# Attention and mixture-of-experts layer: the last turns of the first stage written as one list per engine, its turns in another order and one turn less deep

## What was changed

Five things are changed in the first stage; the second stage is as before.

- On every engine the steps of a turn stand in another order. The TensorE steps of the router (`norm2T`, `router`, `rank`) run four turns behind the input instead of five, `project` three instead of four, `queries` and `keys` in the same turn as the input. `DEEP` stays 6.
- The PSUM banks are dealt out anew to the steps, and the waits that guard them follow.
- The six emptying turns are replaced on each engine by one straight list of steps, in which `project(31)` stands ahead of `norm2T(30)`.
- In these lists the weight work of the second stage's first tile (`unit_high`, `unit_low`) and the loads of its first rows stand at other places.
- On TensorE, `free=False` leaves out the wait for the bank inside a step; the list states the waits that are needed ahead of it.

```diff
-        b_xT, b_q, b_k, b_v = bank[5], bank[1], bank[0], bank[6]
-        b_max, b_pv = (bank[7], bank[3]), (bank[4], bank[4])
-        b_heads, b_full, b_wo = bank[3], bank[7], bank[1]
-        b_n2T, b_router, b_rank = bank[0], bank[2], bank[5]
+        b_xT, b_q, b_k, b_v = bank[0], bank[1], bank[0], bank[4]
+        b_max, b_pv = (bank[7], bank[2]), (bank[2], bank[5])
+        b_heads, b_full, b_wo = bank[1], bank[6], bank[4]
+        b_n2T, b_router, b_rank = bank[1], bank[0], bank[3]
...
@@ TensorE
             def turn(t_):
-                maxT(t_ - 2, 0)
-                score_products(t_ - 2, 1)
-                shifted_products(t_ - 2, 0)
-                norm2T(t_ - 5)
-                queries(t_ - 1)
-                router(t_ - 5)
-                maxT(t_ - 2, 1)
-                keys(t_ - 1)
-                shifted_products(t_ - 2, 1)
-                o_heads(t_ - 3)
-                project(t_ - 4)
-                attend(t_ - 2, 0, 0)
-                attend(t_ - 2, 0, 1)
                 score_products(t_ - 1, 0)
+                values(t_ - 1)
+                attend(t_ - 2, 1, 0)
                 inputsT(t_)
-                values(t_ - 1)
-                rank(t_ - 5)
                 o_full(t_ - 3)
-                attend(t_ - 2, 1, 0)
+                norm2T(t_ - 4)
                 attend(t_ - 2, 1, 1)
+                maxT(t_ - 1, 0)
+                score_products(t_ - 1, 1)
+                shifted_products(t_ - 1, 0)
+                router(t_ - 4)
+                queries(t_)
+                project(t_ - 3)
+                maxT(t_ - 1, 1)
+                keys(t_)
+                shifted_products(t_ - 1, 1)
+                o_heads(t_ - 2)
+                attend(t_ - 1, 0, 0)
+                attend(t_ - 1, 0, 1)
+                rank(t_ - 4)
...
             with pe.Fori(FIRST, PAIRS) as n:
                 turn(n)
-            for n in range(PAIRS, PAIRS + DEEP):
-                turn(n)
+
+            need(pe, "k_ready", 128)
+            need(pe, "o_ready", 30)
+            need(pe, "oT_ready0", 31)
+            need(pe, "next_row_done", 28)
+            score_products(31, 0, free=False)
...
+            attend(31, 1, 1, free=False)
+            need(pe, "raw_logits_out", 29)
+            router(29, free=False)
+            need(pe, "xnT_ready", 30)
+            o_heads(31, free=False)
+            need(pe, "exp_done1", 127)
+            o_full(31, free=False)
+            need(pe, "max_done1", 128)
+            rank(28, free=False)
+            need(pe, "x1_done", 31)
+            project(31, free=False)
+            need(pe, "o_ready", 32)
+            norm2T(30, free=False)
+            need(pe, "next_row_done", 29)
+            rank(29, free=False)
+            need(pe, "raw_logits_out", 30)
+            router(30, free=False)
+            need(pe, "next_row_done", 30)
+            rank(30, free=False)
+            need(pe, "xnT_ready", 31)
+            norm2T(31, free=False)
+            need(pe, "raw_logits_out", 31)
+            router(31, free=False)
+            need(pe, "next_row_done", 31)
+            rank(31, free=False)
@@ VectorE
-            for n in range(PAIRS, PAIRS + DEEP):
-                turn(n)
-                if n == LOWS_AT:
-                    for u in range(UNITS):
-                        unit_low(0, 0, u)
...
+            residual(31)
+            picked_of(29)
+            stats2_of(31, 0)
+            stats2_of(31, 1)
+            aggr2_of(31, 0)
+            aggr2_of(31, 1)
+            for u in range(UNITS):
+                unit_low(0, 0, u)
+            row_of_of(29)
...
+            picked_of(31)
+            part_sum_of(31)
+            top_sum_of(31)
+            row_of_of(31)
+            inv_top_of(31)
+            pick_rows_of(31)
```

More of the change, by code:

```diff
@@ L354, in _ @@
                 turn(n)
-            for n in range(PAIRS, PAIRS + DEEP):
[L357 to L361, removed]
-                turn(n)
+            sp.wait_ge(s["tags_stored"], 16 * TAG_PIECES)
+            sp.wait_ge(s["shared_stored"], 16 * AHEAD)
+            for tile in range(AHEAD):
+                load_rows(tile, tile, True)
+            store_x1(27)
+            load_ctx(31)
+            store_shared(27)
+            store_x1(28)
+            load_x_again(29)
+            store_shared(28)
+            store_x1(29)
+            load_x_again(30)
+            store_shared(29)
+            store_x1(30)
+            load_x_again(31)
+            store_shared(30)
+            store_x1(31)
+            store_shared(31)
             sp.wait_ge(s["shared_stored"], 16 * PAIRS)
@@ L470, in _ @@
                 turn(n)
-            for n in range(PAIRS, PAIRS + DEEP):
-                turn(n)
+            scatter(26, 0)
+            scatter(26, 1)
+            scatter(26, 2)
+            scatter(26, 3)
+            var2_of(28)
+            rstd2_of(28)
+            fill_tokens(27)
+            norm2_apply(28, 0)
+            scatter(27, 0)
+            scatter(27, 1)
+            scatter(27, 2)
+            scatter(27, 3)
+            norm2_apply(28, 1)
+            fill_tokens(28)
+            var2_of(29)
+            rstd2_of(29)
+            norm2_apply(29, 0)
+            norm2_apply(29, 1)
+            fill_tokens(29)
+            fill_tokens(30)
+            fill_tokens(31)
+            var2_of(30)
+            rstd2_of(30)
+            norm2_apply(30, 0)
+            norm2_apply(30, 1)
+            scatter(28, 0)
+            scatter(28, 1)
+            var2_of(31)
+            rstd2_of(31)
+            norm2_apply(31, 0)
+            norm2_apply(31, 1)
+            scatter(28, 2)
+            scatter(28, 3)
             for p in range(PAIRS - LAST, PAIRS):
@@ L623, in turn @@
                 top_exp(t_ - 4)
+                k_out(t_, 0, 0)
+                k_out(t_, 0, 1)
+                k_out(t_, 1, 0)
+                k_out(t_, 1, 1)
+                oT_out(t_ - 1, 0)
+                fill_rows(t_ - 4)
+                exps(t_ - 1, 1, 0)
+                exps(t_ - 1, 1, 1)
+                exps(t_ - 1, 1, 2)
             act.wait_ge(s["consts_loaded"], 16 * N_CONSTS)
@@ L636, in _ @@
                 turn(n)
-            for n in range(PAIRS, PAIRS + DEEP):
-                turn(n)
-                if n == HIGHS_AT:
-                    for u in range(UNITS):
-                        unit_high(0, 0, u, 1)
+            exps(30, 1, 3)
+            o_fullT_out(29)
+            oT_out(30, 1)
+            v_out(31)
+            exps(31, 0, 0)
+            exps(31, 0, 1)
+            exps(31, 0, 2)
+            exps(31, 0, 3)
+            xn2T_out(28)
+            o_fullT_out(30)
+            fill_rows(28)
+            oT_out(31, 0)
+            exps(31, 1, 0)
+            exps(31, 1, 1)
+            exps(31, 1, 2)
+            exps(31, 1, 3)
+            logits_out(28)
+            fill_rows(29)
+            xn2T_out(29)
+            oT_out(31, 1)
+            logits_out(29)
+            top_exp(28)
+            o_fullT_out(31)
+            for u in range(UNITS):
+                unit_high(0, 0, u, 1)
+            fill_rows(30)
+            xn2T_out(30)
+            top_exp(29)
+            logits_out(30)
+            top_exp(30)
+            fill_rows(31)
+            xn2T_out(31)
+            logits_out(31)
+            top_exp(31)
             def unit_silu(tile, u):
@@ L916, in turn @@
                 max_of(t_ - 2, 1, 3)
+                top_of(t_ - 5)
                 stats1_of(t_, 0)
+                residual(t_ - 4)
                 q_less_max(t_ - 2, 1)
+                index_of(t_ - 5)
+                stats2_of(t_ - 4, 0)
                 stats1_of(t_, 1)
-                top_of(t_ - 5)
                 less_top_of(t_ - 5)
-                index_of(t_ - 5)
                 index_f_of(t_ - 5)
+                aggr2_of(t_ - 4, 0)
+                picks_of(t_ - 5)
                 exp_sum_of(t_ - 5)
-                picks_of(t_ - 5)
+                picked_of(t_ - 5)
+                part_sum_of(t_ - 5)
                 aggr1_of(t_, 0)
+                stats2_of(t_ - 4, 1)
                 aggr1_of(t_, 1)
-                part_sum_of(t_ - 5)
                 inv_sum_of(t_ - 3)
-                picked_of(t_ - 5)
+                aggr2_of(t_ - 4, 1)
+                normalise(t_ - 3)
+                row_of_of(t_ - 5)
+                next_row_of(t_ - 5)
                 top_sum_of(t_ - 5)
-                normalise(t_ - 3)
-                residual(t_ - 4)
+                pick_rows_of(t_ - 5)
                 inv_top_of(t_ - 5)
[L935 to L938, removed]
                 norm1_apply(t_, 0)
+                rows_f_of(t_ - 5)
+                rows_i_of(t_ - 5)
+                weights_of(t_ - 5)
                 norm1_apply(t_, 1)
+                max_of(t_ - 1, 0, 0)
+                max_of(t_ - 1, 0, 1)
+                max_of(t_ - 1, 0, 2)
+                max_of(t_ - 1, 0, 3)
             for h in range(2):
@@ L973, in _ @@
                 turn(n)
```

(262 more changed lines are left out.)

190 lines of the change are left out of this document (77 added, 113 removed).

## What the kernel has to compute

```python
x = x + attention(layernorm(x), ctx, ctx)          # softmax(q k / sqrt(8)) v, then Wo
h = layernorm(x)
out = swiglu(h, shared_gate_up, shared_down)
probs = softmax(h @ gate_weight.T)
top_p, sel = top_k(probs, 2); top_p /= sum(top_p) + 1e-8
for e in range(8):
    out = out + cw[..., e:e+1] * swiglu(h, experts_gate_up[e], experts_down[e])
x = x + out
```

## Where the time went without the edit

| what | value |
|---|---|
| time, median of 3 runs (lowest to highest) | 1433.63 us (1432.16 to 1435.66) |
| the profiled execution: its own time, and its span | 1436.77 us, 1434.9 us |
| busy in the span: PE, DVE, ACT, POOL | 94%, 68%, 56%, 40% |
| PE busy and granted clock, 100 to 200 us | 94.96 of 100 us, 1.00 |
| the same, 440 to 460 us | 6.26 of 20 us, 0.52 |
| the same, 460 to 480 us | 8.14 of 20 us, 0.54 |
| the same, 560 to 1400 us | 840.00 of 840 us, 1.00 |
| first transposes of the second stage (PE), first up product | 467.53 us, 472.83 us |

### Profiler output for the unedited kernel

The page is one execution under the profiler, slowest core; times in us unless marked ns, Lnnn a source line. Parts: engine busy times, 40 slices in busy tenths (PEclk is TensorE's granted clock), DMA queues, the critical chain, the costliest instruction groups (busy, mean ns, idle before and its releaser), DMA issues.

```text
span 1434.9 us, 45969 instructions
## 1 busy us (share of the span) xinstructions
PE 1350.5 (94%) x14507; PEld 1262.4 (88%) x14508; DVE 979.8 (68%) x2643; ACT 808.9 (56%) x1772; POOL 576.9 (40%) x565
## 2 busy tenths in 40 slices
PE   5889999999984899999999999999999999999996
PEld 4667777777763799999999999999999999999996
DVE  4678888888874666666666666666666666666663
ACT  3667777777772455555555555555555555555552
POOL 0156665566655333333333333333333333333333
PEclk9999999999995899999999999999999999999998
DMA  1143333322221455555555555555555555554552
GB/s 41 39 133 105 116 105 81 81 76 72 76 74 49 111 122 152 137 144 142 137 141 139 137 139 137 125 135 134 136 136 138 139 139 137 139 137 117 143 134 40
DMA packets 152771, 165.61 MB, mean 115 GB/s; under 512 B 21919, under 2 KB 124058, under 8 KB 152730
## 3 DMA queue, kind: packets, MB, share of 16 engines
q1 hardware_dynamic: 118970, 143.03, 32.9%
q0 software_dynamic: 33760, 22.04, 11.4%
HBM read 132.48 MB, written 32.60 MB: 115 GB/s over the span
## 4 chain that ended last, share of the span: by engine, by line
PE 66%; issue 1%; DVE 1%; POOLq 0%; POOL 0%; ACT 0%; ACTq 0%; DVEq 0%
PE bank L1055 65%; PE bank L1371 2%; POOLq L79 0%; DVE w_tile L898 0%; POOL xn L426 0%; DVE past L998 0%; DVE past L994 0%; DVE skip_f L999 0%; DVE expert_f L996 0%; POOL rstd L417 0%; DVE hidden_unit L1007 0%; PE bank L1284 0%; ACT silu_unit L647 0%; DVE hidden_unit L1010 0%; ACTq L79 0%
## 5 line engine op out<-in xcount | busy, mean ns | idle before, releaser
L487 POOL DMA_INDIRECT out_rows<-weighted,rows_in x206 | 332.5, 1614 | 621.9 <-DVE weighted L1022 569.1
L1055 PE MATMUL bank<-x_high,w_tile 128*128 128x256 f32 x3090 | 570.0, 286 | 5.8 <-DVE x_low L1015 4.6
L1055 PEld LDWEIGHTS bank<-x_high,w_tile 128*128 128x128 f32 x3090 | 481.7, 192 | 6.5 <-issue 6.5
L1055 PE MATMUL bank<-x_low,w_tile 128*128 128x256 f32 x1545 | 437.7, 283 | 0.0
L1055 PE MATMUL bank<-down_weights,hidden_unit 128*128 x3296 | 384.9, 275 | 1.7 <-DVE hidden_unit L1010 1.7
L1055 PEld LDWEIGHTS bank<-down_weights,hidden_unit 128*128 128x128 f32 x3296 | 377.2, 192 | 1.9 <-issue 1.9
L1007 DVE TENSOR_TENSOR hidden_unit<-bank,silu_unit 128x512 f32<-128x512 f32 x309 | 213.7, 692 | 149.9 <-ACT silu_unit L647 134.3
L1055 PEld LDWEIGHTS bank<-x_low,w_tile 128*128 128x128 f32 x1545 | 296.6, 192 | 0.0
L647 ACT ACTIVATE silu_unit<-bank 128x512 f32<-128x512 f32 x309 | 184.6, 597 | 174.6 <-PE bank L1055 174.3
L898 DVE TENSOR_TENSOR w_tile<-raw_tile,w_tile 128x512 fp32r<-128x512 f32 (+1 forms) x412 | 266.3, 647 | 4.1 <-ACT w_tile L598 3.9
L598 ACT ACTIVATE w_tile<-raw_tile 128x512 fp32r<-128x512 f32 (+1 forms) x412 | 244.9, 595 | 4.8 <-DMA raw_tile<-in_up_weights 2.7
(11 more groups left out here) (122 smaller groups left out, 1247.7 us busy)
## 6 DMA issues: line engine op xcount, KB each, us to landing
raw_tile<-in_up_weights SPq DMA_DIRECT2D x103, 512.0 KB, 3.7
raw_tile<-in_up_weights SPq DMA_DIRECT2D x103, 448.0 KB, 4.3
rows_in<-routed_rows SPq DMA_DIRECT2D x103, 130.0 KB, 2.2
x_in<-in_x SPq DMA_DIRECT2D x32, 128.0 KB, 2.3
x_again<-in_x SPq DMA_DIRECT2D x32, 128.0 KB
out_rows<-x SPq DMA_DIRECT2D x32, 128.0 KB, 2.1
routed_rows<-xn SPq DMA_DIRECT2D x32, 128.0 KB
down_weights<-in_down_weights SPq DMA_DIRECT2D x9, 448.0 KB
```

The costliest lines, as they stand in the source:

```text
L487: pool.indirect_dma_start(out[:, :], bass.IndirectOffsetOnAxis(rows_in[slot][:, half, AT_TOKEN:].bitcast(I32), 0), weighted[n][half][:], N ...
L1055: return pe.matmul(o_, l_, r_, start=start, stop=stop)
```

## Forecast, written ahead of the run

TensorE was taken to bound both stages, but order, not work, to bind at the first stage's end. From 1433.6 us, 9 us (fill and drain) and 3 us (loop) came off: 1421.6, say 1422 us, range 1406 to 1437.

## Timing with the edit

New time over old: 0.9939, so faster.

The changed kernel takes 1426.03 us (median of 5 runs, 1425.07 to 1426.51) against 1435.66 us of the kernel before in the same session: a ratio of 0.9939, 95% interval 0.9924 to 0.9954, so 0.6% faster.

A forecast was written before the change was run, and what follows sets the result against it.

The forecast's parts named there:

- 9 us won where the first stage empties: End of the first stage, with fill: earlier project(31), weight low parts moved, one pipeline step less; together about 9 us.
- 3 us won in the looped turns: The 25 looped turns: only TensorE's gaps, at most 16 us, can be won; a fifth expected, 3 us.
- That order binds at the end of the stage, and not work: End of the first stage: project(31) waits behind norm2T of pair 30, at 452.62 though its transposes run at 443.74.
- That the projection of pair 31 runs 7 us earlier: TensorE's list at the stage's end: project(31) put first could run near 446, some 7 us earlier.
- That the chain from there to the norm's transposes moves along and gets 2 us longer, for router steps on VectorE: project(31) to norm2T(31): the 7 us chain moves along, less about 2 us for VectorE's router steps of pairs 28 and 29.
- That the low parts of the first weight tile, put ahead of the last pair's row numbers, give 2 us: VectorE at the stage's end: 2.45 us of work ahead of row_of(31) goes into an earlier gap, winning 2 us.
- Perhaps 2 us more from a pipeline one step less deep, in fill and drain: First stage's fill and drain: one pipeline step less in each gives perhaps 2 us more.
- That a looped turn gets 0.12 us shorter: Looped turns of 12.75 us: shorter distances between producer and consumer win gaps, 3 us over 25 turns.
- a fifth of the gaps: Looped turns: of TensorE's gaps, 0.63 us a turn and at most 16 us in all, a fifth is won, 3 us.
- The strongest way to the other side: Looped turns: TensorE waits 0.8 us more in each, 20 us, giving 1445 us; chance of slower 0.14.

## Looking back

### Why the prediction was right in the total and wrong in the loop

The forecast was 1422 us, made of 9 us won where the first stage empties and 3 us won in the looped turns. Measured were 1426.03 us, against 1435.66 us before, at a ratio of 0.9939 (0.9924 to 0.9954).

**The main cause** is that the work of the last pair comes through the emptying pipeline sooner, and what made it so is above all the straight lists, one per engine, that replace the emptying turns. From the input transposes of pair 31 to the first up product of the second stage it took 63.6 us before and 50.8 us after. The straight lists make 7.2 us of these 12.8 us: with the lists alone replaced by generic emptying turns the stretch took 58.0 us and the kernel 1433.57 us, no different from before. What the order of steps, the waits left out on TensorE and the moved loads make each within these lists was not measured. The new turns, in which projection and router follow the input more closely, make 3.5 us, and the low parts of the first weight tile, moved out of the way of row_of(31), about 2.1 us. The looped turns took back 5.3 us. That leaves 7.5 us of the 9.6 us measured; the rest lies mostly at the start of the stage, which moves by 3 us by itself.

**That order binds at the end of the stage, and not work: right.** TensorE was busy 6.26 of 20 us from 440 to 460 us before, and 6.47 of 20 us after. It still idles two thirds of that time; the work of the last pair merely ends sooner.

**That the projection of pair 31 runs 7 us earlier: right for that step, too little for the change.** With this step alone moved up in the kernel before, the projection ran 7.4 us earlier. In the changed kernel it is 13.8 us earlier, counted from pair 31's input: 4.5 us with the new turns alone and 9.3 us by the lists, in which the norm transposes of pair 30 come 6.1 us earlier too (36.6 to 30.5 us after that input).

**That the chain from there to the norm's transposes moves along and gets 2 us longer, for router steps on VectorE: right in sign, short in size, wrong in cause.** It took 7.0 us before and 10.2 us after (441.85 to 452.03 us), 3.2 us longer. VectorE's part of it got shorter, from 3.7 to 2.7 us between the start of the projection and the end of the moments. What grew was the wait for GpSimd: before, it took up the moments 0.15 us after VectorE had them; now VectorE had them at 444.56 us and GpSimd began on them at 448.88 us, 4.3 us later, behind two scatters. With these scatters put behind the norm, the first up product came 2.8 us sooner and the one run took 1423.18 us. With the projection alone moved up, in the kernel before, only 3.2 of the 7.4 us reached the second stage: the residual is written to the single buffer x1, which GpSimd still read for pair 30, and GpSimd then waited 1.76 us for ScalarE. Moving one engine's step up pays only as far as the other engines' lists and buffers follow.

**That the low parts of the first weight tile, put ahead of the last pair's row numbers, give 2 us: right.** From norm2T(31) to the first up product it was 13.2 us before and 11.0 us after.

**Perhaps 2 us more from a pipeline one step less deep, in fill and drain: 3.5 us in the drain, in the fill not told apart.** The start of the stage moves by 3 us from one execution to the next of the same old opening code (pair 7's input at 102.89 and at 99.68 us; 100.59 us in the changed kernel).

**That a looped turn gets 0.12 us shorter: wrong, it gets 0.23 us longer,** from 12.75 to 12.99 us, which costs 5.3 us over 24 turns instead of winning 3. This is the step that failed. The forecast took a fifth of the gaps as gain without asking which new waits the order makes. The waits of TensorE in the changed kernel from 200 to 400 us are of one kind:

```profile
PE bank L1252 <- ACT oT L596: 15.5, 16, 1.0
```

and in the kernel before of two smaller ones, with a rest of 0.2 us:

```profile
PE bank L1055 <- ACT k_ab L524: 5.7, 16, 0.4
PE bank L1055 <- ACT probsT L543: 3.3, 15, 0.2
```

These are 0.97 us a turn against 0.58 us. Part of it comes back: TensorE's busy time per turn falls from 95.07% of 12.75 us, 12.12 us, to 92.23% of 12.99 us, 11.98 us.

The longer wait stands ahead of the first scores of the next pair, which fill banks 0 to 3. Before the change, attend wrote its output for the first batch to bank 4 and rank its counters to bank 5, and these scores waited for neither. Now attend writes to bank 2 and rank to bank 3, both shortly ahead of the scores, so ScalarE must first empty the one (oT) and VectorE the other (next_row). The trace names oT, which ends last, but three things end within 0.3 us of each other. From the turn in which the scores start at 397.04 us, ACT and DVE:

```profile
394.45 1.88 ACT L569 ACTIVATE k_ab<-bank,bk_slot,shape_consts 128x240 f32<-128x240 f32 x4 [0.33 <-issue]
396.21 0.40 ACT L596 ACTIVATE oT<-bank 128x256 f32<-128x256 f32 x1
396.42 0.17 DVE L940 TENSOR_TENSOR next_row<-bank,next_row 128x8 f32<-128x8 f32 x1
```

In the first emptying step of the changed kernel next_row ends last, at 423.02 us (PE):

```profile
423.37 1.09 PE L1252 MATMUL bank<-k_ab,q_ab 32*128 32x240 f32 x16 [1.04 <-DVE next_row L940]
```

In a looped turn of the kernel before k_ab ends last (ACT, then PE):

```profile
393.75 1.44 ACT L524 ACTIVATE k_ab<-bank,bk_slot,shape_consts 128x240 f32<-128x240 f32 x3
...
395.43 1.09 PE L1055 MATMUL bank<-k_ab,q_ab 32*128 32x240 f32 x16 [0.36 <-ACT k_ab L524]
```

The keys k_ab, which the scores read, are done at 396.33 us, next_row at 396.59 and oT at 396.61 us. Another bank for attend alone would therefore win next to nothing, by estimate 0.1 us: in the first emptying step the scores started 0.35 us after next_row ended, which in the looped turn would be 396.94 instead of 397.04 us. With both banks elsewhere the keys would hold the scores. Before the change the scores started 0.24 us after k_ab ended (395.19 to 395.43 us), which in the changed turn would be 396.57 us, so by estimate the two guards together cost up to 0.5 of the 0.97 us. On the Trainium skill's page "PSUM — Partial Sum Buffer", section "PSUM bank collisions raise a hardware error", the rule is to guard PSUM by bank and quadrant, by bank in its simple version, and not by address; this kernel guards by bank, and its trace shows the guards of banks 3 and 2 end 0.26 and 0.28 us after the keys.

That the banks and the order cause the loss follows from the code and these rows; no run with other banks was made. A run shows that a delay at this place is paid in full: with the values' products put ahead of these scores, the scores started 1.3 us later and the turn grew by 1.3 us wherever the granted clock stayed at 1.00. In the other turns the clock fell, in one of them to 0.50 for some 2 us; over all turns the growth was 1.6 us on average, and the kernel took 1474.47 us.

The total lies near the forecast by luck, because two errors of opposite sign met: 3.8 us more at the end of the stage than the 9 us forecast for fill and drain, 8.3 us less in the loop. The strongest way to the other side had TensorE wait 0.8 us more in each looped turn, for the projection or for k_ab ahead of the scores. It was real in kind: the wait ahead of the scores grew, and k_ab is one of the three things it is for. In size all waits grew by 0.39 us a turn, and the turn by 0.23 us.

### What to carry to other kernels

Judge a reordered pipeline in two parts, measured between the same two instructions: the steady turn times its count, and the drain. Here the new turns were worth nothing without the lists (5.6 us won in the drain, 5.3 to 5.7 us lost in the loop), and the lists made the gain. For the last item write down the whole chain over all engines, with buffers: each move on one engine was cut short by the list of another, here GpSimd's scatters, worth 2.8 us. Before moving a step into a gap, look up which buffer it needs freed and where the freeing instruction stands in its own engine's list; a step of 0.7 us moved into a gap of 0.97 us cost 48 us in all. And when a trace names one releaser, look at when the others ended: here a second one stood 0.02 us behind it.

### What the runs showed of the hardware

In the emptying code the first scatter of pair 28 is followed by an idle time of 3.1 to 3.8 us on GpSimd, while scatters are otherwise 0.3 us apart, and the program has no wait there. It follows that scatter wherever it stands: 447.88 us in the changed kernel ([3.25 <-issue]), 452.25 us when the scatters stand behind the norm ([3.17 <-issue]), and in the kernel before 3.66 us. The cause is open. In the changed kernel it lies on the path that ends the stage: with the first two scatters put behind the norm the first up product came 2.8 us sooner.

A scatter's row ends before its data has landed. The last scatter of pair 27 ends at 429.53 us in the changed kernel, the copy that waits for it starts at 430.99 us:

```profile
428.57 0.96 POOL L458 DMA_INDIRECT routed_rows<-rows,rows_i  x1 [0.30 <-issue]
429.57 0.80 POOL L438 TENSOR_SCALAR xn<-x,mv,rstd 128x128 f32<-128x128 f32 x1
430.99 0.19 POOL L446 COPY rows<-shape_consts 128x4 int32<-128x4 int32 x1 [0.61 <-DMA routed_rows<-rows,rows_i]
```

The Trainium skill's page "Perfetto Trace Analysis", section "DMA Instruction — SWDGE (GPSIMD)", says that the profiled end is when the descriptors are written, not when the data is moved; the trace agrees, with at most 1.46 us from that end to the landing that released the copy.
